# Three transformer layers on one core: the order of TensorE's work in pipelined attention, layer norm in three pieces, and another rotation of the PSUM banks

## The chip, the core and the metric

The kernel runs on 1 core of one Trainium2 chip. The metric is the device time of one execution in microseconds (us). The core's engines run their own instruction queues side by side and meet at semaphores: TensorE (PE; its weight loads are a row of their own, PEld), VectorE (DVE), ScalarE (ACT), GpSimd (POOL) and SyncE (SP, which issues most DMAs).

## The reference

The input `x` is 8 sequences (here called batches) of 256 tokens with 288 channels. A rotation stage comes first, then three layers with a condition vector each, of which the third has four experts in place of one MLP:

```
x = x + rotation of x in a 64-dimensional subspace          # one matrix exponential per batch
for each of 3 layers:
    shift, scale, gate (twice) = split(silu(cond) @ W_ada + b_ada, 6)
    h = layernorm(x) * (1 + scale) + shift
    q, k, v = split(h @ W_qkv + b_qkv)                       # 16 heads of 18 channels
    o = softmax(q @ k.T / sqrt(18)) @ v
    x = x + gate * (o @ W_proj + b_proj)
    h = layernorm(x) * (1 + scale2) + shift2
    x = x + gate2 * (gelu(h @ W1 + b1) @ W2 + b2)            # layer 3: the best 2 of 4 experts, weighted
```

All is float32. The kernel splits operands of the scores and of the MLP into a rounded part and a remainder, and multiplies the parts.

## The kernel before

After the rotation stage (the first 460 us or so) come three times attention and MLP. The change is in attention alone, in `build`, in the blocks of ScalarE (L450 to 633), VectorE (L637 to 1177) and TensorE (L1181 to 1685).

Attention of a layer is a software pipeline over the 8 batches `b`, written out by hand: every engine has its own list of calls, executed in that order, and each call waits for semaphores that other engines raise. In the turn of batch `b` (with `t = b + l * B`), the softmax and the values of `b` run, the projections of batch `a_ = b + 1` are finished, its maxima are taken, the output of batch `b - 1` is projected and added to `x`, and batch `n = b + 2` is normalised, transposed and begins its projections. The 16 heads go in 4 groups `g` of 4 heads, each in 32 of 128 partitions; a turn so has four slots, and a slot of TensorE is (L1525 to 1604): `scores(b, g)`, other work, `products(a_, g)`, `values(b, g)`, other work.

What the names do, with their TensorE lines:

- `qk` (L1420): one q or k projection for 4 heads, 256 tokens; `v` (L1430): v for 128 tokens; `project` (L1412): output projection for 128 tokens.
- `products` (L1445): plain scores of batch `a_` for 4 heads, from which VectorE takes the maxima (`maxima`, L1010, `nmax`). They use PSUM banks 2 to 5 (`BS + j`), which the real `scores` of the slot (L1475, three matmuls of parts for each) have filled, once ScalarE has made the exponentials (`exps`, L540, into `p_t`).
- `maxima` of TensorE (L1455): transposes `nmax`, which VectorE then adds to the rounded q (`add_maxima`, L1003) so that the exponentials are of the score less its maximum.
- `values` (L1490): exponentials times v into bank 2, 128 rows by 32 columns of the array for each head. It waits for all four exponentials and for VectorE's first maximum of the group, since bank 2 holds the plain scores of that head. ScalarE copies the result out (`o_copy`, L547, `o_pad`), and the next `scores` wait for that copy and for all four maxima of the group.
- `output` (L1396), VectorE's `normalise` (L975, L976), `output_transpose` (L1404), ScalarE's `output_transposed` (L521), `project`, VectorE's `update` (L988, L989): the way of `b - 1` back into `x`.
- `ln_stats`, `ln_variance`, `ln_rsqrt`, `ln_apply` (L904 to L935) of VectorE, `transposes` (L1373), ScalarE's `modulate` (L488): batch `n` to `h_t`. `rounded` (L527) on ScalarE and `rests` (L996) on VectorE split q and k. `split_w1` (ScalarE) and `rest_w1` (VectorE, L959, L961) split the MLP's weights in the turn of batch 0.

PSUM has 8 banks. Banks 2 to 5 hold scores and products; `BA, BB, BC, BD = 0, 1, 7, 6` go round among projections, transposes and outputs (`hps`, L199, and the last argument of the calls). Waits on `t_lo`, `t_ve`, `t_xd`, `t_nma`, `t_oTe` keep a bank until its reader is done. VectorE's list for a turn is L1024 to 1070, ScalarE's L559 to 597. Ahead of batch 0 a prologue makes batch 0's projections and maxima (L1496 to 1523). The DMAs of a turn are one gate load on GpSimd's queue per batch.

## Time and profile before

| | |
|---|---|
| median of 3 runs | 2146.15 us (2140.58 to 2146.58) |
| the profiled execution | 2136.28 us, span 2134.3 us |
| TensorE busy | 1830.8 us, 86% of the span |
| VectorE, ScalarE, GpSimd busy | 1292.8 (61%), 857.0 (40%), 212.1 (10%) us |
| mean granted TensorE clock | 0.879 of full |
| attention, each of three layers | about 290 us |

The span is one execution on the core. Busy time is an average over stages that differ: in the rotation stage the granted clock is 0.5, in the later ones mostly 0.9 and more. The rows of stages give a stretch from one time to another, its length, then the busy time of PE, PEld, DVE, ACT and POOL in it (with the number of instructions), the granted TensorE clock as a share of 2.4 GHz, the DMA engines' busy share and GB/s. In a row of a timeline, the part in brackets is the engine's idle time ahead of the instruction and what ended it; "issue" is time in which the engine waited for nothing the profile shows. Matmul ends are modelled, so that matmuls on neighbouring rows can overlap by up to 0.1 us.

### The profile page before, as it was taken

How to read it: one execution, taken by the hardware profiler on the slowest of the kernel's cores; microseconds unless marked ns; L12 is line 12 of the kernel's file. 1: busy time of each engine (PE TensorE's matmuls, PEld its weight loads, DVE VectorE, ACT ScalarE, POOL GpSimd, SP SyncE). 2: the span in 40 equal slices, each digit the busy share in tenths (PEclk: the TensorE clock that was granted, in tenths of full speed). 3: DMA queues.
4: the chain of work that ended last, by engine and by line, in shares of the span. 5: the costliest groups of instructions: out<-in, count | busy, mean ns of one | idle time of the engine just before them, and what ended most of it. 6: DMA issues, size and time to landing. Idle time of an engine off the chain costs nothing.

```text
span 2134.3 us, 35036 instructions
## 1 busy us (share of the span) xinstructions
PE 1830.8 (86%) x12604; PEld 1401.8 (66%) x12604; DVE 1292.8 (61%) x3840; ACT 857.0 (40%) x1699; POOL 212.1 (10%) x176
## 2 busy tenths in 40 slices
PE   4468777688988889989988899889979999999997
PEld 2144544456666578866665788666657979889797
DVE  3676777436666556566565565565654686776764
ACT  3211111124444456244444562444444544544542
POOL 1000000010000000100000001000000332233232
PEclk8555555589999999999998999899999999999999
DMA  4411000001000020010000200010000333233230
GB/s 129 94 40 38 2 1 0 1 3 38 23 7 7 4 35 11 9 34 27 7 7 4 34 12 15 25 35 7 6 5 12 109 105 110 81 102 111 97 100 23
DMA packets 76120, 80.38 MB, mean 38 GB/s; under 512 B 39380, under 2 KB 66690, under 8 KB 75994
## 3 DMA queue, kind: packets, MB, share of 16 engines
q1 hardware_dynamic: 73114, 69.20, 11.8%
q0 software_dynamic: 2880, 9.44, 1.7%
q8 instruction: 86, 1.41, 0.3%
q14 instruction: 40, 0.33, 0.0%
HBM read 76.04 MB, written 2.53 MB: 37 GB/s over the span
## 4 chain that ended last, share of the span: by engine, by line
PE 72%; DVE 13%; issue 7%; ACT 4%; SPq 2%; DMA 1%; DVEq 1%; POOL 0%; POOLq 0%; ACTq 0%
PE ps L1420 13%; PE ps L1643 5%; PE ps L1645 5%; PE ps L1644 5%; PE ps L1490 5%; PE ps L1475 4%; PE ps L1412 4%; PE ps L1632 3%; PE ps L1633 3%; PE ps L1634 3%; PE ps L1430 3%; DVE nmax L1010 3%; PE ps L1210 2%; PE ps L1445 2%; SPq L312 2%
## 5 line engine op out<-in xcount | busy, mean ns | idle before, releaser
L1010 DVE TENSOR_REDUCE nmax<-ps 128x2 f32<-128x512 f32 x384 | 238.6, 685 | 141.5 <-PE ps L1445 141.5
L610 ACT ACTIVATE g<-ps,b_sb 128x512 f32<-128x512 f32 x216 | 149.0, 690 | 309.1 <-PE ps L1635 282.2
L1643 PE MATMUL ps<-w2h,mid_h 128*128 128x288 f32 x864 | 259.2, 300 | 0.0
L1117 DVE TENSOR_TENSOR mid_l<-g,mid_h 128x512 fp32r<-128x512 f32 x216 | 187.9, 884 | 115.6 <-ACT mid_h L611 112.1
L1644 PE MATMUL ps<-w2l,mid_h 128*128 128x288 f32 x864 | 256.5, 297 | 0.0
L1645 PE MATMUL ps<-w2h,mid_l 128*128 128x288 f32 x864 | 256.0, 296 | 0.0
L540 ACT ACTIVATE p_t<-ps 128x512 f32<-128x512 f32 x384 | 198.2, 602 | 107.1 <-PE ps L1475 107.1
L1490 PE MATMUL ps<-p_t,v_sb 128*32 128x256 f32 x1536 | 107.3, 397 | 86.0 <-DVE nmax L1010 54.7
L1632 PE MATMUL ps<-h_hi,w1h 128*128 128x512 f32 x432 | 175.5, 406 | 4.2 <-ACT mid_h L611 3.3
L1633 PE MATMUL ps<-h_lo,w1h 128*128 128x512 f32 x432 | 172.1, 398 | 0.0
L1634 PE MATMUL ps<-h_hi,w1l 128*128 128x512 f32 x432 | 171.5, 397 | 0.0
L1644 PEld LDWEIGHTS ps<-w2l,mid_h 128*128 128x128 f32 x864 | 164.6, 190 | 0.4
L1645 PEld LDWEIGHTS ps<-w2h,mid_l 128*128 128x128 f32 x864 | 164.4, 190 | 0.0
L1643 PEld LDWEIGHTS ps<-w2h,mid_h 128*128 128x128 f32 x864 | 164.1, 190 | 0.4
L1420 PE MATMUL ps<-h_t,wq 96*128 96x256 f32 (+1 forms) x576 | 153.2, 413 | 7.5 <-issue 3.2
L611 ACT ACTIVATE mid_h<-ps,b_sb 128x512 fp32r<-128x512 f32 x216 | 147.4, 683 | 0.0
L418 POOL DMA_DIRECT2D gate<-mods_scratch x24 | 13.1, 547 | 1317.4 <-DVE x_sb L989 816.2
L1420 PE MATMUL ps<-h_t,wk 96*128 96x256 f32 (+1 forms) x576 | 143.8, 401 | 0.0
L1251 PE MATMUL ps<-early_sb,sc_small 64*128 64x258 f32 (+2 forms) x128 | 80.0, 726 | 74.3 <-DVE early_sb L765 72.4
L465 ACT ACTIVATE early_sb<-ps 64x258 f32<-64x258 f32 (+2 forms) x64 | 24.8, 388 | 295.9 <-PE ps L1251 295.9
L1420 PEld LDWEIGHTS ps<-h_t,wq 96*128 96x128 f32 (+1 forms) x576 | 110.8, 201 | 37.6 <-issue 14.6
L1420 PEld LDWEIGHTS ps<-h_t,wk 96*128 96x128 f32 (+1 forms) x576 | 111.0, 198 | 32.2 <-issue 16.4
(275 smaller groups left out, 3332.4 us busy)
## 6 DMA issues: line engine op xcount, KB each, us to landing
wraw<-in_L_cond_w_dram SPq DMA_DIRECT2D x17, 1296.0 KB, 6.4
wraw<-in_L_cond_w_dram SPq DMA_DIRECT2D x17, 1152.0 KB, 5.6
wraw<-in_L_cond_w_dram SPq DMA_DIRECT2D x51, 144.0 KB, 5.8
gate<-mods_scratch POOLq DMA_DIRECT2D x48, 144.0 KB, 3.3
x_sb<-in_x_dram SPq DMA_DIRECT2D x1, 2304.0 KB, 22.6
out_dram<-x_sb POOLq DMA_DIRECT2D x4, 576.0 KB, 5.3
early_sb<-in_L_cond_W_dram SPq DMA_DIRECT2D x1, 2268.0 KB
early_sb<-in_L_cond_W_ada_dram SPq DMA_DIRECT2D x1, 1944.0 KB, 17.2
```

The lines of the kernel that those rows point to most:

```text
L540: act.activation(p_t[:, j, :, :], ps[:, BS + j, :].rearrange("p (m t) -> p m t", m=LT), ACT.Exp, scale=SCALE).then_inc(s["t_exp"], 1)
L610: act.activation(g32[:, m % GRING, :], ps[:, 2 + m % 3, :], ACT.Gelu_apprx_tanh, bias=bias, scale=1.0)
L1010: V.tensor_reduce(nmax[:, :, h, ONE], ps[:, BS + j, :].rearrange("p (l t) -> p l t", l=LT), AX.X, ALU.max, negate=True).then_inc(s["t_mxd" ...
L1117: V.tensor_tensor(mid_l[:, m, :], g32[:, m % GRING, :], mid_h[:, m, :], ALU.subtract).then_inc(s["m_lo"], 1)
L1420: last = pe.matmul(ps[:, bank, (g % 2) * T:(g % 2 + 1) * T], (wq, wk)[which][0:kk, k, g * HJ:(g + 1) * HJ, :].rearrange("p h d -> p (h d)" ...
L1490: last = pe.matmul(ps[j * HP:(j + 1) * HP, BS, 0:T], v_sb[:, b % 2, m, g * HJ + j, :], p_t[:, j, m, :], start=(m == 0), stop=(m == LT - 1))
L1632: pe.matmul(out, w1h[:, k, mm], h_hi[:, k, :], start=(k == 0), stop=False)
L1633: pe.matmul(out, w1h[:, k, mm], h_lo[:, k, :], start=False, stop=False)
L1634: pe.matmul(out, w1l[:, k, mm], h_hi[:, k, :], start=False, stop=False)
L1643: pe.matmul(out, mid_h[:, m, ii], w2h[:, m, :], start=(m == 0), stop=False)
L1644: pe.matmul(out, mid_h[:, m, ii], w2l[:, m, :], start=False, stop=False)
L1645: last = pe.matmul(out, mid_l[:, m, ii], w2h[:, m, :], start=False, stop=(m == FT - 1))
```

## The change

Three lists of calls are written in another order. On TensorE every slot gets a piece between `products` and `values`, v moves to the end of slot 3 (first half, in bank BD) and into slot 1 (second half, BC), the output's second half goes to BD, the output projection stands around the products of slot 2, and x is transposed at the end of slot 1. On VectorE layer norm of a batch is in three pieces in three places, a turn earlier in part, and `rests(a_, 1, 1)` stands inside a group of maxima. On ScalarE copies change places. The banks and the waits follow. The prologue has one `v` more, of batch 1.

```diff
-            return wide(BA, k) if k < 2 else wide(BB, 0) if alone else spare()
+            return wide(BA if alone else BB, k) if k < 2 else wide(BB, 0) if alone else spare()
...
                 for b in range(B):
                     t, a_, n = b + l * B, b + 1, b + 2
+                    if a_ < B:
+                        v_copy(a_, 0, BD)
                     exps(t, 0)
-                    o_copy(t, 0)
                     if a_ < B:
                         rounded(a_, 1, 0, BA)
+                    o_copy(t, 0)
                     if b == 0:
                         split_w1(l, 0)

                     exps(t, 1)
+                    if a_ < B:
+                        rounded(a_, 1, 1, BA)
                     if b:
                         output_transposed(t - 1)
                     if a_ < B:
-                        v_copy(a_, 0, BC)
+                        v_copy(a_, 1, BC)
                     o_copy(t, 1)
-                    if a_ < B:
-                        rounded(a_, 1, 1, BA)
                     if b == 0:
                         split_w1(l, 1)

                     exps(t, 2)
-                    if a_ < B:
-                        v_copy(a_, 1, BC)
                     if n < B:
                         modulate(l, n)
                     o_copy(t, 2)
...
                     if n < B:
                         rounded(n, 0, 0, BB)
+                        rounded(n, 0, 1, BC)
                     if b == B - 1:
                         modulate_mlp(l, 0, 0, first_chunk=True)
                     o_copy(t, 3)
-                    if n < B:
-                        rounded(n, 0, 1, BC)
                     if b == B - 1:
                         modulate_mlp(l, 0, 1, first_chunk=True)
...
-                    op = ps[:, (BB, BC)[lt], :].rearrange("p (h e) -> p h e", h=H)
+                    op = ps[:, (BB, BD)[lt], :].rearrange("p (h e) -> p h e", h=H)
-                def update(b, banks=(BB, BC)):
+                def update(b, banks=(BC, BA)):
...
-                def maxima(b, g):
-
-                    for j in range(HJ):
+                def maxima(b, g, heads=range(HJ)):
+
+                    for j in heads:
...
                 maxima(0, 0)
                 rests(0, 1, 1, BB)
                 maxima(0, 1)
-                add_maxima(0, 0, BB)
+                add_maxima(0, 0, BA)
                 maxima(0, 2)
+                ln_stats(2 * LT, LT)
+                ln_variance(LT)
                 maxima(0, 3)
+                ln_rsqrt(LT)
                 rests(1, 0, 0, BB)

                 for b in range(B):
...
                     add_maxima(b, 1, BA)
                     if b:
                         normalise(t - 1, 0)
+                        normalise(t - 1, 1)
                     if a_ < B:
                         maxima(a_, 0)
-                    if b:
-                        normalise(t - 1, 1)

                     if a_ < B:
                         rests(a_, 1, 0, BA)
                     if n < B:
                         dve.wait_ge(s["n_T"], units_a[l] + a_ + 1)
-                        ln_stats(n * LT, LT)
-                        ln_variance(LT)
+                        ln_apply(n * LT, LT)
                     if a_ < B:
-                        maxima(a_, 1)
-                    if n < B:
-                        ln_rsqrt(LT)
-                    if a_ < B:
+                        maxima(a_, 1, (0,))
                         rests(a_, 1, 1, BA)
-                    if n < B:
-                        ln_apply(n * LT, LT)
+                        maxima(a_, 1, (1, 2, 3))
                     if b == B - 1:
                         dve.wait_ge(s["n_T"], units_a[l] + B)
                         layer_norm(0, CT, thrice=True)

                     if a_ < B:
-                        add_maxima(a_, 0, BB)
+                        add_maxima(a_, 0, BA)
+                    if n + 1 < B:
+                        ln_stats((n + 1) * LT, LT)
+                        ln_variance(LT)
+                    if a_ < B:
                         maxima(a_, 2)
+
+                    if b:
+                        update(o)
+                    if n + 1 < B:
+                        ln_rsqrt(LT)
                     if b == 0:
                         rest_w1(l, 0)
-                        rest_w1(l, 1)
-                    elif b < B - 1:
-                        update(o)
-                    else:
-                        update(o, (BC, BA))
-
                     if a_ < B:
                         maxima(a_, 3)
                     if n < B:
                         rests(n, 0, 0, BB)
                     if b == 0:
+                        rest_w1(l, 1)
                         rest_w1(l, 2)

                 for i in range(CB):
...
-                        last = pe.transpose(ps[:, (BB, BC)[lt], g * P:(g + 1) * P], o_pad[:, g, lt * P:(lt + 1) * P], ident[:])
+                        last = pe.transpose(ps[:, (BB, BD)[lt], g * P:(g + 1) * P], o_pad[:, g, lt * P:(lt + 1) * P], ident[:])
...
                 qk(0, 2, BA)
                 qk(0, 3, BA)
                 products(0, 0)
+                v(0, BD)
                 pe.wait_ge(s["t_lo"], t0 * 4 + 1)
                 qk(1, 2, BB)
                 qk(1, 3, BB)
                 products(0, 1)
                 pe.wait_ge(s["t_lo"], t0 * 4 + 2)
-                v(0, BC)
+                v(1, BC)
+                products(0, 2)
                 pe.wait_ge(s["t_lo"], t0 * 4 + 3)
-                v(1, BA)
-                products(0, 2)
+                maxima(0, 0, BA)
                 pe.wait_ge(s["t_lo"], t0 * 4 + 4)
-                maxima(0, 0, BB)
-                pe.wait_ge(s["t_ve"], t0 * LT + 2)
+                pe.wait_ge(s["t_ve"], t0 * LT + 1)
                 transposes(units_a[l] + 1, 1)
                 products(0, 3)
                 pe.wait_ge(s["n_h"], units_a[l] + 2)
-                pe.wait_ge(s["t_nma"], t0 * 2 + 1)
                 qk(0, 0, BB)
                 qk(0, 1, BB)
+                pe.wait_ge(s["t_ve"], t0 * LT + 2)
                 qk(1, 0, BC)
                 qk(1, 1, BC)
+                v(0, BD)

                 for b in range(B):
                     t, a_, n = b + l * B, b + 1, b + 2
                     scores(b, 0)
-                    if a_ < B:
-                        pe.wait_ge(s["n_h"], units_a[l] + a_ + 1)
-                    else:
+                    if b == 0:
                         pe.wait_ge(s["t_nma"], t * 2 + 1)
+                    elif b > 1:
+                        pe.wait_ge(s["t_xd"], t * LT - 1)
                     maxima(b, 1, BA)
-                    if a_ < B:
-                        pe.wait_ge(s["t_lo"], t * 4 + 4 + 1)
                     if b:
+                        if a_ < B:
+                            pe.wait_ge(s["t_lo"], t * 4 + 4 + 1)
                         output(t - 1, 0)
-                    if a_ < B:
-                        pe.wait_ge(s["t_lo"], t * 4 + 4 + 2)
-                    if b:
+                        if a_ < B:
+                            pe.wait_ge(s["t_ve"], t * LT + LT + 1)
                         output(t - 1, 1)
                     if a_ < B:
                         pe.wait_ge(s["t_nma"], t * 2 + 2)
                         qk(0, 2, BA)
                         products(a_, 0, t)
+                        qk(0, 3, BA)
                     values(b, 0)
-                    if a_ < B:
-                        qk(0, 3, BA)
-
-                    scores(b, 1)
                     if b:
                         output_transpose(t - 1)
-                    if a_ < B:
-                        v(0, BC)
-                        products(a_, 1, t)
-                    values(b, 1)
+
+                    scores(b, 1)
                     if a_ < B:
                         pe.wait_ge(s["t_lo"], t * 4 + 4 + 3)
                         qk(1, 2, BA)
                         qk(1, 3, BA)
+                        products(a_, 1, t)
+                        pe.wait_ge(s["t_lo"], t * 4 + 4 + 2)
+                        v(1, BC)
+                    values(b, 1)
+                    if n < B:
+                        if b:
+                            pe.wait_ge(s["t_oTe"], t)
+                        else:
+                            pe.wait_ge(s["t_ve"], t * LT + LT + 1)
+                        transposes(units_a[l] + n, 0)

                     scores(b, 2)
                     if a_ < B:
-                        if b:
-                            pe.wait_ge(s["t_oTe"], t)
-                        maxima(a_, 0, BB)
-                        pe.wait_ge(s["t_ve"], t * LT + LT + 1)
-                        v(1, BC)
-                    if n < B:
                         pe.wait_ge(s["t_lo"], t * 4 + 4 + 4)
-                        transposes(units_a[l] + n, 0)
+                        maxima(a_, 0, BA)
+                    if b:
+                        if a_ < B:
+                            pe.wait_ge(s["t_ve"], t * LT + LT + 2)
+                        else:
+                            pe.wait_ge(s["t_xd"], t * LT - 2)
+                        project(t - 1, 0, BC)
                     if a_ < B:
                         products(a_, 2, t)
+                    if b:
+                        pe.wait_ge(s["t_nma"], t * 2 + (3 if a_ < B else 2))
+                        project(t - 1, 1, BA)
                     values(b, 2)
-                    if b == B - 1:
-                        project(t - 1, 0, BC)
-                        project(t - 1, 1, BA)
-                    elif b:
-                        pe.wait_ge(s["t_nma"], t * 2 + 2 + 1)
-                        project(t - 1, 0, BB)
-                        pe.wait_ge(s["t_ve"], t * LT + LT + 2)
-                        project(t - 1, 1, BC)
+                    if n < B:
+                        pe.wait_ge(s["n_h"], units_a[l] + n + 1)
+                        qk(0, 0, BB)

                     scores(b, 3)
                     if n < B:
-                        pe.wait_ge(s["n_h"], units_a[l] + n + 1)
-                        pe.wait_ge(s["t_nma"], t * 2 + 2 + 1)
+                        qk(0, 1, BB)
                         if b:
                             pe.wait_ge(s["t_xd"], t * LT)
-                        qk(0, 0, BB)
-                        qk(0, 1, BB)
+                        else:
+                            pe.wait_ge(s["t_ve"], t * LT + LT + 2)
+                        qk(1, 0, BC)
                     if b == B - 1:
                         transposes_mlp(units_m[l], 0, first_chunk=True)
                     if a_ < B:
                         products(a_, 3, t)
+                    if n < B:
+                        qk(1, 1, BC)
                     values(b, 3)
                     if n < B:
-                        pe.wait_ge(s["t_ve"], t * LT + LT + 2)
-                        if b:
-                            pe.wait_ge(s["t_xd"], t * LT + 1)
-                        qk(1, 0, BC)
-                        qk(1, 1, BC)
+                        v(0, BD)
                     if b == B - 1:
                         pe.wait_ge(s["t_xd"], t * LT + 1)
                         transposes_mlp(units_m[l] + 1, 1, first_chunk=True)
                 for lt in range(LT):
-                    pe.wait_ge(s["n_h"], units_m[l] + lt + 1)
+                    pe.wait_ge(s["n_h"], units_m[l] + 1)
                     output((l + 1) * B - 1, lt)

                 ne = len(experts[l])
```

TensorE, slot 0 of a steady batch, after its scores, before (L1455 transposed maxima, L1396 outputs, L1420 q, L1445 products, L1490 values):

```order
L1455 MATMUL ps<-ident,nmax 128x128 x4
L1396 MATMUL ps<-ident,o_pad 128x128 x8
L1420 MATMUL ps<-h_t,wq 128x256 x3
L1445 MATMUL ps<-k_r,q_r 128x256 x8
L1490 MATMUL ps<-p_t,v_sb 32x256 x8
L1420 MATMUL ps<-h_t,wq 128x256 x3
```

The same place on TensorE after the change:

```order
L1455 MATMUL ps<-ident,nmax 128x128 x4
L1396 MATMUL ps<-ident,o_pad 128x128 x8
L1420 MATMUL ps<-h_t,wq 128x256 x3
L1445 MATMUL ps<-k_r,q_r 128x256 x8
L1420 MATMUL ps<-h_t,wq 128x256 x3
L1490 MATMUL ps<-p_t,v_sb 32x256 x8
L1404 MATMUL ps<-ident,o_tok 96x128 x6
```
The second q projection has moved from behind values to between products and values, and the transposes of o (L1404), which were in slot 1, stand at the end.

TensorE, slot 2 after its scores, before (L1430 v, L1373 transposes of x, L1412 output projection):

```order
L1455 MATMUL ps<-ident,nmax 128x128 x4
L1430 MATMUL ps<-wv,h_t 128x288 x3
L1373 MATMUL ps<-ident,xn 96x128 x6
L1445 MATMUL ps<-k_r,q_r 128x256 x8
L1490 MATMUL ps<-p_t,v_sb 32x256 x8
L1412 MATMUL ps<-wp,o_t 128x288 x6
```

That slot of TensorE after the change:

```order
L1455 MATMUL ps<-ident,nmax 128x128 x4
L1412 MATMUL ps<-wp,o_t 128x288 x3
L1445 MATMUL ps<-k_r,q_r 128x256 x8
L1412 MATMUL ps<-wp,o_t 128x288 x3
L1490 MATMUL ps<-p_t,v_sb 32x256 x8
L1420 MATMUL ps<-h_t,wq 128x256 x3
```
v and the transposes of x have left this slot; the output projection stands in two halves on both sides of the products, and the first q projection of the batch after the next stands at the end.

VectorE, from the end of layer norm in the turn's middle, before (the lines of VectorE are one lower after the change; xn is layer norm's result, k_lo a remainder, q_r the q to which maxima are added):

```order
L925 SCALAR_TENSOR_TENSOR ln<-ln 128x2
L996 TENSOR_TENSOR k_lo<-ps,k_r 128x512
L935 TENSOR_SCALAR xn<-x_sb,ln 128x288 x2
L1003 TENSOR_TENSOR q_r<-ps,q_r 128x512
L1010 TENSOR_REDUCE nmax<-ps 128x2 x4
L988 TENSOR_TENSOR acc<-ps,gate 128x288
L989 TENSOR_TENSOR x_sb<-x_sb,acc 128x288
```

And on VectorE after the change:

```order
L995 TENSOR_TENSOR q_lo<-ps,q_r 128x512
L934 TENSOR_SCALAR xn<-x_sb,ln 128x288 x2
L1009 TENSOR_REDUCE nmax<-ps 128x2
L995 TENSOR_TENSOR k_lo<-ps,k_r 128x512
L1009 TENSOR_REDUCE nmax<-ps 128x2 x3
L1002 TENSOR_TENSOR q_r<-ps,q_r 128x512
L903 BN_STATS st<-x_sb 128x6 x2
```
The scaling of x (xn) is now ahead of a group of maxima, the k remainder stands behind the first of the four, and the statistics that follow `add_maxima` are those of a later batch.

## Rows read from the trace of the kernel before

**Rows 1.** Stages: layer 0 batch 0, batches 1 to 5, batch 6; batch 0 twice.

```profile
493.73:526.28 32.55, 27.42 (x267) 19.51 (x266) 21.86 (x46) 18.34 (x33) 0.00 (x0) 1.00 0.00 1
526.28:696.52 170.24, 152.79 (x1461) 111.45 (x1460) 105.23 (x255) 75.89 (x160) 2.72 (x5) 1.00 0.08 23
696.52:727.34 30.82, 25.70 (x263) 17.92 (x263) 16.48 (x29) 13.11 (x28) 0.54 (x1) 0.99 0.03 6
...
917.89:953.64 35.75, 30.52 (x267) 21.61 (x267) 21.95 (x46) 18.55 (x33) 0.00 (x0) 0.90 0.00 1
...
1344.91:1382.27 37.36, 32.13 (x268) 22.57 (x267) 21.95 (x46) 18.63 (x33) 0.00 (x0) 0.86 0.00 1
```

**Rows 2.** The page, shares of the chain that ended last, by engine.

```profile
PE 72%; DVE 13%; issue 7%; ACT 4%; SPq 2%; DMA 1%; DVEq 1%; POOL 0%; POOLq 0%; ACTq 0%
```

**Rows 3.** Chain, layer 0, batches 3 and 4: start us, length us, what.

```profile
603.03 0.79 PE ps L1404 x6
...
606.66 1.07 PE ps L1490 x16
607.73 2.79 PE ps L1420 x12
...
611.44 0.59 PE ps L1455 x4
612.03 1.46 PE ps L1430 x6
...
616.52 3.11 PE ps L1412 x12
619.63 0.91 PE ps L1475 x22
...
630.00 0.87 PE ps L1396 x8
630.88 1.48 PE ps L1420 x6
```

**Rows 4.** Timeline there: start, length, engine, line, operation, idle before.

```profile
603.40 0.81 DVE L904 BATCH_NORM_STATS2 st<-x_sb 128x6 f32<-128x288 f32 x2
...
608.22 0.16 DVE L920 TENSOR_SCALAR ln<-ln 128x2 int32<-128x2 int32 x1
...
610.17 0.16 DVE L925 SCALAR_TENSOR_TENSOR ln<-ln 128x2 f32<-128x2 f32 x1
...
629.43 2.06 ACT L540 ACTIVATE p_t<-ps 128x512 f32<-128x512 f32 x4 [0.29 <-PE ps L1475]
...
630.04 0.69 DVE L1003 TENSOR_TENSOR q_r<-ps,q_r 128x512 fp32r<-128x512 f32 x1 [0.18 <-PE ps L1455]
...
632.28 0.51 PE L1445 MATMUL ps<-k_r,q_r 32*128 32x256 f32 x8
632.82 2.49 DVE L1010 TENSOR_REDUCE nmax<-ps 128x2 f32<-128x512 f32 x4 [1.43 <-PE ps L1445]
```

**Rows 5.** Timeline, layer 0, batch 0, the end of slot 2.

```profile
517.05 2.62 DVE L959 TENSOR_TENSOR w1l<-wraw,w1h 128x1152 fp32r<-128x1152 f32 x2
...
517.41 0.39 PE L1475 MATMUL ps<-q_r,k_r 32*128 32x256 f32 x4 [0.85 <-ACT o_pad L547]
```

**Rows 6.** Timeline, layer 2, batch 7: outputs followed by values.

```profile
1586.75 1.91 PE L1396 MATMUL ps<-ident,o_pad 128*128 128x128 f32 x8
...
1588.59 0.20 PEld L1490 LDWEIGHTS ps<-p_t,v_sb 128*32 128x32 f32 x8 [0.33 <-issue]
1588.59 1.94 PE L1490 MATMUL ps<-p_t,v_sb 128*32 128x256 f32 x16
```

**Rows 7.** By stage: end of a prologue, third slot of batch 7 twice.

```profile
485.30:490.60 5.30, 5.30 (x14) 4.22 (x14) 2.40 (x4) 0.00 (x0) 0.00 (x0) 0.50 0.02 5
738.10:748.35 10.25, 8.13 (x54) 4.96 (x54) 2.18 (x7) 2.45 (x5) 0.00 (x0) 0.67 0.00 0
1596.45:1605.35 8.90, 6.78 (x53) 4.43 (x53) 1.10 (x3) 2.45 (x5) 0.00 (x0) 0.81 0.01 2
```

More of the change, by code:

```diff
@@ L551, in _ @@
                 rounded(0, 1, 0, BA)
+                v_copy(0, 0, BD)
                 rounded(0, 1, 1, BB)
-                v_copy(0, 0, BC)
-                v_copy(0, 1, BA)
+                v_copy(0, 1, BC)
                 modulate(l, 1)
```

## The prediction

> **What bounds the kernel now.** I read the stages first [rows 1]. A layer's attention is a prologue, then batches 0 to 7; batches 1 to 5 take 170.24 us in each of the three layers, so 34.05 us a batch, with VectorE busy 105.23 of 170.24, ScalarE 75.89 and TensorE 152.79 at a granted clock of 1.00. So TensorE is the engine nearest to full. Then the chain that ended last: 72% of it is TensorE, 13% VectorE [rows 2]. Followed through one batch [rows 3], every piece is TensorE's except one kind of stop, which comes in all four slots: behind `products` (the plain scores of the next batch) stands `values`, which writes a bank that the first `maxima` of VectorE must have read. In the rows of that place, products start at 632.28 and the maxima 0.54 later [rows 4]; one maximum of a four takes 2.49 / 4 = 0.62 from start to start; `values` starts about 1.35 after products, of which TensorE works 0.51. The gap of some 0.85 comes four times a batch: 3.4 of 34.05 us. This gap is what the change can get at; nothing else in the batch stands still for TensorE.
>
> **The change part by part.** *TensorE's order.* The same matmuls are issued, but in each slot one piece now stands between products and values: a q projection in slot 0, v in slot 1, half of the output projection in slot 2, a k projection in slot 3. I add the pieces of [rows 3] in the new order (products 0.51 from [rows 4], single projections as 1.48, a pair as 2.79, one half of the output projection 3.11 / 2 = 1.55):
> Slot 0: scores 0.91, transposed maxima 0.59, outputs 0.87, q 1.48, products 0.51, q 1.48, values 1.07, transposes of o 0.79: 7.70.
> Slot 1: 0.91, k pair 2.79, products 0.51, v 1.46, values 1.07, and then the transposes of x or the copy of o_pad, whichever is later. Where nothing stood behind values, TensorE stood 0.85 on that copy [rows 5]; I take 0.85: 7.59.
> Slot 2: 0.91, 0.59, 1.55, products 0.51, 1.55, values 1.07, q 1.48, and 0.2 because products come at 3.05 and the fourth exponential of the slot ends at 1.00 + 2.06 = 3.06 [rows 4]: 7.86.
> Slot 3: 0.91, 2.79, 0.51, k 1.48, values 1.07, v 1.46: 8.22.
> Sum 31.37. New is one change of shape a slot: full-width work, then the 128x32 tiles of values. In the one place of the trace with that sequence, values' weight loads stood 0.33 after the outputs, while their first matmul began where the last output's modelled end lay [rows 6]. The ends are thus 0 and 0.33 a slot, 31.4 and 32.7 a batch. I take 0.06, near the lower end because the matmul itself was not late: 31.6, a gain of 2.45 a batch, 36.8 us over 15 batches (ends 39.8 and 20).
>
> A rule speaks against the change here: the Trainium skill, "TensorEngine Tiling (Array Packing)", section Key Properties, says that a change of tiling mode drains TensorE. By that rule each of the four new switches is paid in full; with the 0.33 of rows 6 as the size of a drain, the gain is 1.35 a batch and 20 us in all, and by the matmul's start in the same row it is 39.8. I lean to the row.
>
> *VectorE's order.* It must not be late where TensorE now comes sooner. Its instructions are the same ones, but the k remainder stands between the first and the other three maxima of slot 1, and layer norm is cut in three: statistics and variance behind `add_maxima` in slot 2, the inverse root behind `update`, the scaling in slot 1 of the next batch. Slot 1: products at 3.70, first maximum 4.24, remainder and the other maxima (0.62 + 0.61 + 1.87) to 7.34; the next scores, which wait for all four, come at 7.59: 0.25 to spare. Slot 2: add_maxima starts 1.6 after the scores [rows 3, 4], then 0.61, statistics 0.81, six variance steps at 0.195 (the ten steps from 608.22 to 610.17 [rows 4]) 1.2, and the first maximum 0.69: 4.9, where values arrive at 5.28: 0.4 to spare. Slots 0 and 3 leave over 0.8. The inverse root (11 steps, 2.15) lies beside slot 3's first 3.7 us, in which VectorE has nothing that TensorE waits for. So layer norm's cut costs nothing while these two covers of 0.25 and 0.4 hold; each microsecond beyond them is paid in full.
>
> *ScalarE and the banks.* The copies change places but ScalarE is busy under half of a batch [rows 1]; the rounded projection now goes ahead of the copy of o_pad in slots 0 and 3, but it is released when the projection ends, one whole `values` (1.07) before that copy can start, and takes 0.60: free. v in its own bank, outputs into that bank, and x's transposes into the other one add waits for events that lie half a slot back: free. DMA queues keep their order.
>
> *Prologue.* One v more (of batch 1) stands before the first scores: 1.46. The other goes ahead of the last k pair, which the second group of maxima needs, so that VectorE's chain starts 1.46 later, of which I let 0.5 be absorbed. Together +2.4 a layer (1.5 to 3.4), +7.2.
>
> *Batch 0.* New: 7.6, 7.6, 7.5 (values wait for layer norm's statistics and the first maximum, 4.9, then 1.07 and 1.48) and 8.2, plus 0.6 in the next slot, because two w1 remainders at 1.3 each [rows 5] now stand ahead of what slot 0 needs: 31.5 to 31.9, I take 31.7. Before it was 32.55, 35.75 and 37.36 [rows 1]. The two long ones have a granted clock of 0.90 and 0.86 and the first has 1.00: they lost time at half clock (1.2 GHz), and at the first's pace they would be alike. I credit half of that: -0.9, -2.0, -2.8, in all -5.7 (ends -0.5 and -10.5).
>
> *Batch 6.* No x to transpose, no new projections: 7.7, 7.6, 7.2 (0.85 behind values), and an unchanged last slot of 6.3: 29.0 with the switches, for 30.82: -5.4 over the layers.
>
> *Batch 7.* In its third slot the output projection stood behind values, at half clock: 10.25 us at 0.67 [rows 7]. Now it lies in the time in which the exponentials are made. At full clock the slot is 1.00 + 2.06 + 1.07 + about 1.7 = 5.9, at half clock throughout 9.0. I take the middle, 7.4, for slots that were 10.25 in the first layer and 8.90 in the last [rows 7], the second taken between: 28.7 - 22.2 = 6.5 less; +0.2 a layer in slot 0, where transposes now wait for VectorE's normalising: -5.9 (ends -2 and -11).
>
> Sum: -36.8 + 7.2 - 5.7 - 5.4 - 5.9 = -46.6 us. The profiled execution took 2136.28 (span 2134.3); the median of the runs shown is 2146.15, 9.9 above it, so the same gain gives 2090 there and 2100 by the median. I predict 2100. All else (the rotation ahead of the layers, the MLP) is not moved; the MLP's start waits for ScalarE's modulation as before, so that the earlier last output buys nothing.
>
> **Rivals.**
> *VectorE takes over.* For it: the covers are only 0.25 and 0.4, and the remainder and the statistics were put in front of maxima. Against it: VectorE is busy 0.62 of a batch. If it is 0.5 late beyond the covers in slots 1 and 2, a batch is 32.6: the gain falls by 15 us, 2115.
> *More than forecast.* Switches cost nothing (39.8), and without their waits batches 0 and 7 stay at full clock (-10.5 and -11): 2100 - 3 - 5 - 5 = 2087. Against: the prologue's waits, which precede the half clock at 485.3 (0.50 over 5.3 us, [rows 7]), grow.
> *The wait only moves.* If the copy of o_pad comes 0.7 later than in rows 5 in every slot, the 0.85 stands behind values instead of ahead of it, and the time stays near 2145. Against: ScalarE's half-empty queue.
> *Slower.* The clock falls once in each batch. The third slot of batch 7 shows the price: (1 - 0.67) x 10.25 = 3.4 us. At 15 times 3.4 (51 us), with the credits of batches 0 and 7 gone (11.4), the sum is +16: 2162. It decides from 3.1 us a batch if only the steady batches lose, from 2.3 with those credits gone. Against: with four waits a batch the clock was 1.00 through all 15 [rows 1], and the waits become fewer.
>
> **How the numbers follow.** Forecast 0.70, VectorE 0.10, more than forecast 0.12, wait moved 0.04, slower 0.04. What a measurement of this kernel can tell from no change is about 0.3%, 6.4 us. Only the last two cases lie within or beyond that: faster 0.92, same 0.04, slower 0.04. Range: at the low end gain 40, credits full, and the profiled execution as base (2136 - 65 = 2071); at the high end the drain paid in full (20), prologue +10, small credits: 2146 - 21 = 2125. I give 2072 to 2125.
>
> **What would show it.** After: 31.6 us a batch in batches 1 to 5 with clock 1.00; behind products no stop, and values no longer released by VectorE's maxima; VectorE's share near 0.67; the prologue 2 to 3 us longer; the third slot of batch 7 under 8. Wrong would be: scores released by VectorE's maxima in slot 1, or values by them in slot 2 (covers too small); scores released by the copy of o_pad for more than 0.2; a clock under 1.00 in the steady batches; a gap of 0.3 ahead of each values.

## The result and the profile after

The changed kernel took 2110.43 us (median of 4 runs, 2102.93 to 2119.43), the kernel before 2143.64 (median of 4, 2140.58 to 2146.58): ratio 0.9861, 95% interval 0.983 to 0.9892. It is faster, inside the range (2072 to 2125), and 10 us slower than the 2100 predicted. The profiled executions took 2109.7 (span 2107.8) and 2136.28 us, so that the terms below, read from them, are to be set against 26.6.

The stages after, in the order of [rows 1] and then of [rows 7] (from:to, length, busy PE, PEld, DVE, ACT, POOL with instructions, granted clock, DMA share, GB/s):

```profile
491.79:532.33 40.54, 36.88 (x268) 24.05 (x267) 21.83 (x46) 18.79 (x33) 0.00 (x0) 0.75 0.02 3
532.33:689.53 157.20, 156.33 (x1461) 109.68 (x1460) 100.36 (x236) 75.29 (x160) 2.72 (x5) 1.00 0.08 24
689.53:719.27 29.74, 25.27 (x257) 16.80 (x257) 15.49 (x28) 12.63 (x27) 0.54 (x1) 0.95 0.03 7
911.77:952.25 40.48, 36.83 (x269) 24.00 (x268) 21.84 (x46) 18.79 (x33) 0.00 (x0) 0.75 0.02 3
1331.35:1370.31 38.96, 35.30 (x267) 23.26 (x267) 21.15 (x46) 18.79 (x33) 0.00 (x0) 0.78 0.00 0
480.62:487.64 7.02, 6.97 (x20) 5.15 (x21) 6.53 (x22) 0.18 (x1) 0.00 (x0) 0.51 0.01 4
730.30:739.26 8.96, 8.08 (x52) 5.51 (x53) 2.98 (x9) 2.45 (x5) 0.14 (x1) 0.65 0.00 1
```

Batches 1 to 5 went from 170.24 to 157.20 us, TensorE is busy 156.33 of that, and the clock stayed at 1.00. But batch 0 has become longer, 40.54 us for 32.55 [rows 1], at a granted clock of 0.75.

The page's shares of the chain, for [rows 2]:

```profile
PE 75%; DVE 11%; issue 6%; ACT 3%; SPq 2%; DMA 1%; DVEq 1%; POOL 0%; ACTq 0%; POOLq 0%
```

The chain through one steady batch, for [rows 3] (start, length, what):

```profile
599.14 0.44 PE ps L1445 x7
599.58 1.49 PE ps L1420 x6
601.07 1.00 PE ps L1490 x16
602.08 0.79 PE ps L1404 x6
602.87 0.09 issue
602.95 0.98 PE ps L1475 x22
```

The timeline of the same place, for [rows 4, 6]:

```profile
599.07 0.51 PE L1445 MATMUL ps<-k_r,q_r 32*128 32x256 f32 x8
599.51 1.56 PE L1420 MATMUL ps<-h_t,wq 96*128 96x256 f32 x6
599.61 2.48 DVE L1009 TENSOR_REDUCE nmax<-ps 128x2 f32<-128x512 f32 x4 [0.78 <-PE ps L1445]
601.00 0.59 PEld L1490 LDWEIGHTS ps<-p_t,v_sb 128*32 128x32 f32 x16 [0.33 <-issue]
601.00 1.07 PE L1490 MATMUL ps<-p_t,v_sb 128*32 128x256 f32 x16
```

Behind products (599.07) now comes a q projection, and `values` starts at 601.00 as the projection ends; the first maximum was taken meanwhile. The weight load of `values` again stood 0.33, yet its matmul did not.

Batch 0 of the first layer, slot 2 and what followed (timeline; only a part of VectorE's rows):

```profile
509.07 1.87 PE L1445 MATMUL ps<-k_r,q_r 32*128 32x256 f32 x8 [0.15 <-ACT p_t L540]
509.56 0.81 DVE L903 BATCH_NORM_STATS2 st<-x_sb 128x6 f32<-128x288 f32 x2
...
511.58 2.48 DVE L1009 TENSOR_REDUCE nmax<-ps 128x2 f32<-128x512 f32 x4
512.42 1.94 PE L1490 MATMUL ps<-p_t,v_sb 128*32 128x256 f32 x16 [1.49 <-DVE nmax L1009]
...
514.29 2.93 PE L1420 MATMUL ps<-h_t,wq 96*128 96x256 f32 x6
```

The stretch from that `values` on, as a stage:

```profile
512.42:531.70 19.28, 19.27 (x93) 12.21 (x94) 11.07 (x23) 5.08 (x9) 0.00 (x0) 0.50 0.00 1
```

In batch 0 there is no output of an earlier batch to project, so this slot has nothing on either side of products. TensorE stands 1.49 for VectorE, which does layer norm's statistics ahead of its maxima. From here on `values` takes 1.94 instead of 1.07 and one projection 2.93 instead of 1.56: half clock (granted 0.50, 1.2 GHz) for some 19 us, in which TensorE is busy without a break.

The terms, measured from the first scores of a batch to the first of the next, in us:

| | before, layers 0 / 1 / 2 | after | difference of the sum | predicted |
|---|---|---|---|---|
| prologue | 31.33 / 28.82 / 28.82 | 33.17 / 33.00 / 33.02 | +10.2 | +7.2 |
| batch 0 | 32.55 / 35.75 / 37.36 | 40.54 / 40.48 / 38.96 | +14.3 | -5.7 |
| batches 1 to 5 | 170.25 each | 157.20 / 157.18 / 157.29 | -39.1 | -36.8 |
| batch 6 | 30.81 / 30.85 / 31.74 | 29.74 / 29.91 / 29.94 | -3.8 | -5.4 |
| batch 7, to its last scores | 21.01 / 21.38 / 21.09 | 19.99 / 19.82 / 19.24 | -4.4 | -5.9 |

That is -22.8 for -46.6. Of the 26.6 between the two profiled executions the other 3.8 lie ahead of the layers, where nothing was changed: the first q projection of attention starts at 458.62 instead of 462.40. The stretches behind the table's, from the last scores of a layer to the next layer or the end, differ by -1.2, -0.8 and +2.1, which cancel.

### The profile page after: what moved, and what is told of

It is laid out like the page before. It is cut to its first block, busy times and chain, and to the rows that moved or that the text cites. A ratio compares the mean times of both kernels' runs of the same rounds, so it can differ in the third digit from the quotient of the medians.

```text
span 2107.8 us, 35003 instructions
## 1 busy us (share of the span) xinstructions
PE 1864.5 (88%) x12604; PEld 1408.2 (67%) x12604; DVE 1286.8 (61%) x3840; ACT 856.0 (41%) x1699; POOL 212.1 (10%) x176
## 4 chain that ended last, share of the span: by engine, by line
PE 75%; DVE 11%; issue 6%; ACT 3%; SPq 2%; DMA 1%; DVEq 1%; POOL 0%; ACTq 0%; POOLq 0%
PE ps L1420 14%; PE ps L1644 5%; PE ps L1646 5%; PE ps L1645 5%; PE ps L1490 5%; PE ps L1475 5%; PE ps L1412 4%; PE ps L1430 4%; PE ps L1633 3%; PE ps L1634 3%; PE ps L1635 3%; PE ps L1445 2%; PE ps L1210 2%; SPq L312 2%; PE ps L1251 2%
## 5 line engine op out<-in xcount | busy, mean ns | idle before, releaser
L1420 PE MATMUL ps<-h_t,wq 96*128 96x256 f32 (+1 forms) x576 | 167.8, 436 | 7.2 <-issue 3.2
L1420 PE MATMUL ps<-h_t,wk 96*128 96x256 f32 (+1 forms) x576 | 148.2, 404 | 0.0
L1420 PEld LDWEIGHTS ps<-h_t,wq 96*128 96x128 f32 (+1 forms) x576 | 115.5, 213 | 41.5 <-issue 15.6
L1420 PEld LDWEIGHTS ps<-h_t,wk 96*128 96x128 f32 (+1 forms) x576 | 112.2, 200 | 21.6 <-issue 0.7
L1490 PE MATMUL ps<-p_t,v_sb 128*32 128x256 f32 x1536 | 110.4, 408 | 16.9 <-ACT p_t L540 10.2
```

What stands on the lines that cost most here:

```text
L1420: last = pe.matmul(ps[:, bank, (g % 2) * T:(g % 2 + 1) * T], (wq, wk)[which][0:kk, k, g * HJ:(g + 1) * HJ, :].rearrange("p h d -> p (h d)" ...
L1490: last = pe.matmul(ps[j * HP:(j + 1) * HP, BS, 0:T], v_sb[:, b % 2, m, g * HJ + j, :], p_t[:, j, m, :], start=(m == 0), stop=(m == LT - 1))
```

## The experiments

The question was where batch 0 lost the 20 us between forecast and measurement. Two explanations stood against each other: TensorE's wait for VectorE's maximum in slot 2, which layer norm now delays, sets off the half clock by itself; or batch 0's turn has too little work for TensorE around that wait. Each expectation says anew what its theories A and B are. Durations of stages and slots below are from scores to scores, in each run's own profile; each ratio is to the kernel before, run beside it on the same chip. The runs e1 to e4 shared one chip and e5 to e8 another, so between these two groups ratios are to be compared, not times.

**e1_ln_behind.** Statistics and variance go behind the maxima on VectorE:

```diff
-                    if n + 1 < B:
-                        ln_stats((n + 1) * LT, LT)
-                        ln_variance(LT)
                     if a_ < B:
                         maxima(a_, 2)
...
                     if n + 1 < B:
+                        ln_stats((n + 1) * LT, LT)
+                        ln_variance(LT)
                         ln_rsqrt(LT)
```

> VectorE's statistics and variance of layer norm go behind the third group of maxima, so that the first maximum of slot 2 no longer stands behind them. Theory A (TensorE's long wait in slot 2 of batch 0, 1.49 us for that maximum, sets off the half clock of 512 to 531 us): the wait shrinks to about 0.8, the half clock goes, batch 0 falls from 39 to 40.5 us to about 32 in each layer, some 20 us in all. Theory B (batch 0 is at half clock because its whole turn has little work for TensorE, whatever this one wait): batch 0 shrinks by 0.7 us a layer, 2 us in all. Both: batches 1 to 5 stay at 31.44 us, since values are not released by VectorE there.

Measured: 2104.76 us, ratio 0.9813 (0.9776 to 0.9849); the changed kernel's was 0.9861 (0.983 to 0.9892). Batch 0 in the first and the last layer:

```profile
492.35:530.90 38.55, 35.61 (x267) 23.35 (x267) 21.55 (x46) 18.79 (x33) 0.00 (x0) 0.78 0.00 1
...
1332.15:1365.76 33.61, 30.67 (x268) 20.49 (x268) 19.60 (x44) 18.68 (x33) 0.00 (x0) 0.90 0.00 0
```

`values` in slot 2 of that first batch, in the timeline (lines are 1 lower):

```profile
512.28 1.93 PE L1489 MATMUL ps<-p_t,v_sb 128*32 128x256 f32 x16 [0.77 <-DVE nmax L1009]
```

Slot 2 is 0.7 shorter (9.08 for 9.80), which is the wait (0.77 for 1.49). The half clock still begins there in all three layers (`values` 1.93): two batches are 38.55 and 38.58 at 0.78, as theory B has it, and the third is 33.61, where the clock came back sooner. VectorE's order is a part of the loss, not the larger one.

**e2_filler.** Two groups of three useless matmuls (`filler`: the identity times the output projection's weights, into a free bank that nobody reads) in slot 2 of batch 0, where every other batch projects an output:

```diff
+                    else:
+                        pe.wait_ge(s["t_ve"], t * LT + LT + 2)
+                        filler(BC)
                     if a_ < B:
                         products(a_, 2, t)
...
+                    else:
+                        filler(BC)
```

> Adds to the changed kernel, in batch 0 alone, two groups of three matmuls of no use (identity times projection weights, into a bank that is overwritten next) where the other batches have the two halves of the output projection: 2 x 1.5 us more TensorE work a layer. Theory A (the wait sets off the half clock): slots 2 and 3 run at full clock, batch 0 falls from 39 to 40.5 us to 32 or 33 in each layer, some 20 us in all, in spite of more work. Theory B (whole turn too thin, or the clock has nothing to do with this wait): batch 0 keeps its half clock and is as long as now or up to 2 us longer.

Measured: 2092.18 us, ratio 0.9783 (0.9745 to 0.9821). Batch 0 as a stage, then its slot 2 in the timeline (L1419 are the useless matmuls; other lines are 5 higher):

```profile
492.22:523.74 31.52, 29.77 (x279) 20.54 (x278) 19.50 (x44) 18.67 (x33) 0.00 (x0) 1.00 0.00 1
```

```profile
509.18 1.62 PE L1419 MATMUL ps<-wp,ident 96*128 96x288 f32 x6
510.73 0.64 PE L1450 MATMUL ps<-k_r,q_r 32*128 32x256 f32 x8
511.30 1.72 PE L1419 MATMUL ps<-wp,ident 96*128 96x288 f32 x6
512.95 1.07 PE L1495 MATMUL ps<-p_t,v_sb 128*32 128x256 f32 x16
```

Batch 0 is 31.52, 31.54 and 31.54 in the three layers, at full clock: 3.3 us more work on TensorE, and 7.4 to 9.0 us less time a layer. In e5, e6 and e7, which have the same matmuls in batch 0, it is 31.53 or 31.54 in all nine layers. The medians differ by 18 us, less than the 25 of the three batches 0 in the profiles: some 2 us are paid back in the batches behind them, and e2's profiled execution is the fastest of four. These are theory A's times, but the useless matmuls both fill the stop and add work ahead of it; which of the two counts, the next run tells.

**e8_one_filler.** Only the first group, ahead of products, so that VectorE's wait stays:

```diff
+                    else:
+                        pe.wait_ge(s["t_ve"], t * LT + LT + 2)
+                        filler(BC)
                     if a_ < B:
                         products(a_, 2, t)
```

> Of the two groups of three useless matmuls in batch 0 only the one ahead of products, none between products and values. VectorE's statistics stay where they are, so that TensorE still stands behind products for VectorE's maximum, about 1.1 to 1.5 us. If the stop itself brings the half clock: batch 0 as in the changed kernel, 39 to 40.5, and 2104 to 2110. If it is how much TensorE worked around the stop: the 1.5 us more of work keep the clock in most layers, batch 0 at 32 to 33 (the stop still costs 1 to 1.5), 2093 to 2097.

Measured: 2092.15 us, ratio 0.9786 (0.9737 to 0.9835). Batch 0 in the three layers, and the end of its slot 2 in the first:

```profile
500.80:532.24 31.44, 28.20 (x273) 19.57 (x273) 19.52 (x44) 18.69 (x33) 0.00 (x0) 1.00 0.00 1
912.59:945.57 32.98, 29.75 (x275) 20.26 (x274) 19.52 (x44) 18.68 (x33) 0.00 (x0) 0.95 0.00 1
1322.46:1353.90 31.44, 28.20 (x273) 19.57 (x272) 19.52 (x44) 18.68 (x33) 0.00 (x0) 1.00 0.00 1
```

```profile
517.77 1.62 PE L1419 MATMUL ps<-wp,ident 96*128 96x288 f32 x6
519.32 0.64 PE L1450 MATMUL ps<-k_r,q_r 32*128 32x256 f32 x8
521.45 1.07 PE L1495 MATMUL ps<-p_t,v_sb 128*32 128x256 f32 x16 [1.49 <-DVE nmax L1009]
522.45 1.56 PE L1425 MATMUL ps<-h_t,wq 96*128 96x256 f32 x6
```

The stop is the same 1.49 to the hundredth, and `values` behind it runs at full clock. So the stop costs no more than the work that fills it elsewhere (the slot is 7.58, and 7.67 with both groups). What cost 7 to 9 us was the half clock, and 1.55 us of work ahead of the stop is enough to keep it away in the first and third layer, and most of it in the second (slot 2 there is 9.12, with `values` at 1.94). So the stop of 1.49 alone does not bring the half clock; in the changed kernel, where the slot around it is empty, half clock followed it in all three layers.

**e3_behind.** The four pieces go back behind `values`, ScalarE's copies with them; the rest of the change stays. One slot as an example:

```diff
                         products(a_, 0, t)
-                        qk(0, 3, BA)
                     values(b, 0)
+                    if a_ < B:
+                        qk(0, 3, BA)
```

> One part undone: the four pieces (q projection, v, half of the output projection, k projection) go back behind values, and ScalarE's copies with them; layer norm in three pieces, banks and all else as changed. If the stop ahead of values is what the change took out: a batch of 1 to 5 goes from 31.44 to between 34 and 35 us, with values released by VectorE's maxima again. If the gain is from the other moves (layer norm, banks): 31.4 to 32.5 us.

Measured: 2167.53 us (one run, so without an interval). Batches 1 and 2 of the first layer, and products and `values` of batch 3 in the timeline (other lines are 1 higher):

```profile
529.71:566.22 36.51, 32.43 (x295) 23.36 (x294) 22.52 (x53) 15.05 (x32) 0.57 (x1) 0.95 0.28 86
566.22:601.08 34.86, 30.78 (x294) 22.54 (x294) 20.95 (x51) 15.05 (x32) 0.54 (x1) 1.00 0.03 6
```

```profile
595.68 0.51 PE L1446 MATMUL ps<-k_r,q_r 32*128 32x256 f32 x8
...
597.12 1.07 PE L1491 MATMUL ps<-p_t,v_sb 128*32 128x256 f32 x16 [0.93 <-DVE nmax L1010]
```

The wait for the first maximum is back, 0.93, and a batch at full clock is 34.86: 3.4 above the change, 0.8 above the kernel before. Without the piece between products and `values` the whole gain of the steady batches is gone; the rest of the new order by itself gives nothing. Whether the piece would give as much without the rest, no run shows. Six of the fifteen batches took 36.5 to 39.7 (the first here, at 0.95); neither kernel loses the clock there.

**e4_prologue.** In the prologue the q projections of batch 1 go ahead of the last products:

```diff
-                products(0, 3)
                 pe.wait_ge(s["n_h"], units_a[l] + 2)
                 qk(0, 0, BB)
                 qk(0, 1, BB)
+                products(0, 3)
                 pe.wait_ge(s["t_ve"], t0 * LT + 2)
```

> In the prologue the two q projections of batch 1 go ahead of the last group of products of batch 0, which waits for VectorE's maxima. Theory A (waits set off the half clock): TensorE's wait of about 1.5 us there is filled, the half clock after it (5.3 us for 12 matmuls in place of 2.8) goes or shrinks, and the prologue falls from 33 to about 29 us, 8 to 12 us in all. Theory B (only the order counts): 1 to 1.5 us a layer, 3 to 4.5 us in all. Batch 0's half clock may change with it, which both leave open.

Measured: 2110.89 us, ratio 0.9863 (0.9834 to 0.9891), the same as the changed kernel. Batch 0 of the first layer and, in the last row, the end of the prologue ahead of it as stages; then slot 2 of that batch in the timeline:

```profile
493.76:528.37 34.61, 30.96 (x267) 21.14 (x266) 19.50 (x44) 18.79 (x33) 0.00 (x0) 0.90 0.00 1
...
481.48:492.21 10.73, 10.73 (x33) 8.09 (x33) 6.68 (x25) 0.60 (x1) 0.00 (x0) 0.53 0.01 2
```

```profile
514.40 1.07 PE L1490 MATMUL ps<-p_t,v_sb 128*32 128x256 f32 x16 [1.49 <-DVE nmax L1009]
515.41 2.93 PE L1420 MATMUL ps<-h_t,wq 96*128 96x256 f32 x6
```

The waits for maxima ahead of the last products became one wait of 1.56 for ScalarE (h_t), and the half clock at the end of the first prologue grew from 7.0 to 10.7 us: prologues of 34.53, 36.37 and 36.37. So neither theory's shorter prologue came. Batch 0 in return was 34.61, 34.16 and 34.18, with the same stop (1.49 and 1.48) and a half clock of some 6 us instead of 16 to 19; it came behind `values` in the first layer and with it in the others. In this profile the gain is the larger (attention is 859.9 us in all, for 869.4 in the changed kernel), but it is the fastest execution of five, and the median shows no gain.

The same profile has something that speaks against stops as the only cause. The third slot of batch 7 was at full clock in the second and third layer (5.98, granted 1.00), and not in the first (9.09, granted 0.64), with no useless matmul there and the same stops ahead as in the changed kernel's first layer (2.1 and 0.88). The second layer's, as a stage:

```profile
1146.19:1152.17 5.98, 5.10 (x54) 3.43 (x54) 2.12 (x5) 2.45 (x5) 0.14 (x1) 1.00 0.00 0
```

**e5_prologue_fill, e6_batch67_fill, e7_all_fill.** To e2 are added useless matmuls in the prologue (e5), in the stops of batches 6 and 7 and ahead of the MLP (e6), and both (e7); `filler(bank, n)` issues n of them. The prologue's, and two of the others:

```diff
+                filler(BA)
                 products(0, 2)
...
                 transposes(units_a[l] + 1, 1)
+                pe.wait_ge(s["t_ve"], t0 * LT + 2)
+                filler(BC, 5)
                 products(0, 3)
...
+                    if b == B - 1:
+                        filler(BC, 4)
                     values(b, 1)
...
                     output((l + 1) * B - 1, lt)
+                filler(BS + 3, 5)
```

> Adds to the kernel with useless matmuls in batch 0 (2092.18 us, batch 0 at 31.5) useless matmuls in the prologue: three ahead of products(0, 2) and five ahead of products(0, 3), in which TensorE now stands 0.15 to 0.82 us at a time for VectorE's maxima and then works at half clock (480.6 to 487.6 us in the first layer). Theory A (the half clock follows from TensorE's stops, and work in them, of whatever use, holds the clock): VectorE's maxima end when they did (482.2), products(0, 3) therefore end at about 482.5 as before, and the twelve matmuls of q behind them take 2.76 instead of 5.26: the prologue of the first layer 33.2 -> 30.6, those of the others 31.4 -> about 30, in sum some 5 us less: 2087. Theory B (the clock falls on its own there, or the load on the engine is what pulls it down): the useless matmuls run at half clock too and cost 0.5 to 1.5 a layer: 2094 to 2097.

> Adds to the kernel with useless matmuls in batch 0 (2092.18 us) useless matmuls in the stops of batches 6 and 7 (behind values and around products in batch 6, ahead of values and behind them in batch 7, ahead of the MLP's first matmul). Theory A (the stops bring the half clock): batch 6 from 29.95 to about 28.9; batch 7's first three slots from 19.2 to 22.0 to 5.7 + 5.0 + 6.0 = 16.7; the MLP's first seven matmuls at full clock, 1.4 less: about 4 to 5 a layer, 13 us in all: 2079. Theory B (the third slot of batch 7 is at half clock whatever runs ahead of it): the output projection still takes 4.2 or more, and the useless matmuls add up to 1 a layer: 2092 to 2096.

> The useless matmuls of batch 0, of the prologue and of batches 6 and 7 together. Theory A: the gains add up, since each stretch of half clock follows its own stops: 2092 - 5 - 13 = 2074, and batch 0, steady batches as before (31.5, 31.44). Theory B: 2095 to 2101. A third way: with TensorE busier the clock falls somewhere else (in the steady batches or the MLP), 2085 or more, to be seen in the granted clock by stage.

Measured: e5 2082.93 us, ratio 0.974 (0.9691 to 0.9789); e6 2066.27, 0.9677 (0.963 to 0.9725); e7 2065.05, 0.9665 (0.9617 to 0.9713). The end of the first layer's prologue in the timeline of e5 (the last row is cut at its end), and prologue, batches 6 and 7 of the first layer in e7 as stages:

```profile
488.41 2.59 PE L1419 MATMUL ps<-wp,ident 96*128 96x288 f32 x10
490.93 0.66 PE L1450 MATMUL ps<-k_r,q_r 32*128 32x256 f32 x8
491.52 2.65 PE L1425 MATMUL ps<-h_t,wq 96*128 96x256 f32 x11
```

```profile
467.29:498.03 30.74, 30.74 (x149) 24.16 (x150) 17.35 (x42) 5.88 (x11) 8.64 (x6) 0.91 0.01 1
...
687.46:716.50 29.04, 26.67 (x267) 17.96 (x267) 15.51 (x28) 12.63 (x27) 0.54 (x1) 1.00 0.03 6
716.50:732.56 16.06, 15.42 (x164) 10.07 (x165) 10.33 (x38) 8.15 (x18) 0.14 (x1) 1.00 0.01 2
```

Behind the stops that were filled the half clock is gone, as theory A has it; the times are under theory A's (2087, 2079 and 2074), and theory B's began at 2092. In e5 the projections behind the last products take 2.65 us for eleven of twelve rows instead of 5.26 for the twelve, and the prologues are 30.78, 28.06 and 28.06. In e6 and e7 batch 7's slots are 5.04, 5.05 and 5.97 in all six layers, together 16.06 for 19.2 to 22.0 in e2, and batch 6 is 28.9 to 29.0. e7 shows the three layers' attention (from the first q projection to the MLP's first matmul) at 821.9 us, for 869.4 in the changed kernel and 892.2 before. It beats both kernels. No run has useless matmuls in the kernel before, so what they would give there is not known. How much the prologue's part is worth is open by the times: e5's interval overlaps e2's, and e7 is level with e6, although its prologues were 30.74, 29.74 and 28.06 for 33.30, 30.69 and 30.70. (In e7's second layer the first q projections, which nothing is put ahead of, took 3.84 at a clock in part low, for 2.83 in e6.) In e7's profiled execution the first q projection came 5.4 us later than in e6's (467.29 and 461.91), in a stage that is the same in both.

## Why the prediction was right, and where it was off

*Steady batches: right.* 31.6 us were predicted, 31.44 measured; the slots are 7.72, 7.75, 7.67 and 8.30, for 7.70, 7.59, 7.86 and 8.22. Slot 2 needs none of the 0.2 for the exponentials, slot 1 is 0.16 longer. The clock stayed at 1.00. VectorE is busy 100.36 / 157.20 = 0.64 there and is waited for nowhere in the chain; 0.67 was named, from the same instructions, but one batch's layer norm has moved out of this stretch (236 instructions for 255).

*The switch of shape: the row was right.* The added pieces make 31.37, the batch takes 31.44, which leaves 0.02 for a switch, where 0 and 0.33 were the ends and 0.06 was taken. The slots differ by more than that both ways, so the 0.02 is a remainder and no measurement; but in the timeline `values` begins at 601.00, without a gap behind the projection. The rule of the Trainium skill that a change of tiling mode drains TensorE ("TensorEngine Tiling (Array Packing)", Key Properties) would have left a gain of 20 in all by the price given to it; no such price is in this trace.

*VectorE's covers: right.* They hold in the steady batches. The same step (statistics 0.81, variance 1.2, first maximum 0.69) was applied to batch 0, where it leaves a wait, and gave its slot 7.5; at full clock that slot is 7.58 in e8. So this estimate of the wait was good too.

*Batch 0: the step that failed.* The prediction wrote that the two long ones of before "lost time at half clock" and credited half of that loss, -5.7 in all, with ends of -0.5 and -10.5; measured +14.3, which is 20.0 of the 23.8 by which the sum was off. It had no term for a half clock in the new batch 0. It knew the price of the half clock, and counted the wait in slot 2, but not that the slot had been emptied around it. Before, v (1.46 [rows 3]) and the transposes of x stood there; the change put the output projection in their place, and in batch 0 there is none. The rival "slower" set the price of a fallen clock (3.4 us each time) and looked for it in the steady batches, where it did not come; it came in batch 0, at 7.4 to 9.0 a layer by e2. With the clock held, batch 0 is 31.5 and the next batch 32.13 instead of 31.44 for the two w1 remainders (0.7; 0.6 was predicted): 32.2 together, for 31.7 predicted.

*Prologue: mis-sized by half clock.* +10.2 for +7.2. The rival "more than forecast" did note that its waits grow. In the first layer it is +1.84 although it begins at half clock in both kernels; in the others +4.2. In e2 the same prologue took 33.18, 31.39 and 31.39, which is +7.0, as predicted: what the changed kernel has above that is mostly half clock in the first projections of the second and third layer (the first twelve matmuls take 4.30 in the second, 2.83 in e2), behind the same stop of 1.58 in both. Why the clock fell in one and not in the other, nothing here shows. With the waits filled (e5) these prologues are 28.06 with the additional v, under the 28.82 of before.

*Batch 7: in two layers the end at half clock came instead of the middle.* The output projection does lie beside the exponentials now, as predicted, but at half clock (slots of 8.96 and 8.90, granted 0.65); in the third layer the slot is 7.56. Predicted were 7.4 and, at half clock throughout, 9.0. With the stops filled the slot is 5.97, the predicted 5.9 for full clock; e4 has the same in two layers without that. *Batch 6* lacks 1.6 of its 5.4: its last slot is 7.1 to 7.4 and not 6.3; with the stops filled it is 6.28.

*The sums as written.* The credits of batches 0 and 7 (5.7 and 5.9) make 11.6, not 11.4; the +16 beside it is right. The range's ends, added from the ends of the terms, come to about 2074 and 2128, not 2071 and 2125; the result lies inside either way.

In sum: for the steady batches the mechanism and its size were right. The terms at the ends of the pipeline were off, batch 0 above all, where TensorE was left idle and the clock fell. That the time came within 10 us of the forecast all the same is in part luck: the profiled gain in the changed stages is half of the forecast one, 22.8 for 46.6, and another 3.8 came from a stage that the change does not touch. With its idle places filled (e7) the new order has the ratio 0.9665, where 2100 / 2146.15 = 0.9785 was predicted; this is not the order's worth alone, since useless matmuls also take away half clock that the kernel before has in its prologue and batch 7.

## What to carry to other kernels

When a slot of a pipeline is filled with work from another turn, look at the first and last turns, where that work doesn't exist: the slot is then empty, and TensorE's clock can fall for longer than the slot lasts. Price such a place by what it does to the clock behind it, from a row at half clock, and not by its wait alone. If nothing useful can be put there, matmuls into a free bank that nobody reads were cheap here: both groups of batch 0 left its slot 2 at 7.67, where it is 7.58 with one group and the wait.

## What was not expected of the hardware

A stop of 1.49 us, or several of 0.15 to 0.82, was followed by 7 to 19 us at half clock, while TensorE worked without a break in them (19.27 of 19.28 us in batch 0 of the first layer). The same 1.49 brought three different outcomes: half clock at once and 19 us long (changed kernel, first layer), half clock after 1 us and some 6 us long (e4, first layer), none (e8, first layer). Between the first and the last the work ahead of the stop differs. Between the first and e4 the order of batch 0 is the same and only the prologue is another. What decides when the clock falls and how long it stays low is not settled. The Trainium skill tells of the like ("TensorE: Matmul & The Clock Gate", section A second HAM failure mode: psum-queue depth-cycling: short stops between groups of matmuls let the clock swing), and this trace agrees in part: the stop of 1.49 was followed by a granted clock of 0.50 in the changed kernel and of 1.00 in e8.
